# Two Mamba layers with a later RNN: reordered side work, three tiles for its products, one for the widened u

## The chip, the core and the metric

The kernel runs on one core of one Trainium2 chip. The engines are TensorE (PE; its weight loads are shown as PEld), VectorE (DVE), ScalarE (ACT), GpSimd (POOL) and SyncE (SP, which issues the DMA transfers). The metric is the device time in microseconds; lower is better. "Before" has a median of 2260.92 us over three runs.

## What is computed

The input x has 4096 tokens of 256 numbers. A first mixer is two Mamba layers with 512 channels and 16 states per channel, gated by a feed-forward net; a second mixer is a recurrent net, gated by a second feed-forward net. Cut to what matters here:

```python
def _mamba_block(x, norm_w, Win, conv_w, conv_b, Wx, Wdt, bdt, A_log, Dp, Wout):
    xn = x * rsqrt(mean(x * x) + EPS) * norm_w
    xc, z = split(einsum('bld,ed->ble', xn, Win), 2)
    xc = silu(causal_conv4(xc, conv_w) + conv_b)
    dt, Bm, Cm = split(einsum('ble,re->blr', xc, Wx), [64, 80])
    delta = softplus(einsum('blr,er->ble', dt, Wdt) + bdt)
    deltaA = exp(delta[..., None] * A)                       # A = -exp(A_log)
    BX = (delta * xc)[..., None] * Bm[:, :, None, :]
    hs = scan(deltaA, BX)                                    # h = deltaA * h + BX
    y = einsum('blen,bln->ble', hs, Cm) + Dp * xc
    return einsum('ble,de->bld', y * silu(z), Wout)

xn = layernorm(x); s = xn
for i in range(2): s = s + _mamba_block(s, ...)
x = x + s * silu(expert_1_of_ffn(xn))          # 256 -> 512 -> 256, relu
xn = layernorm(x)
x = x + rnn(xn) * silu(eight_experts(xn))      # tanh recurrence; expert c takes the tokens of chunk c, gelu
```

All of it is done in float32.

## The kernel before

**Units.** The tokens are cut into 8 chunks of 512. A *unit* is one Mamba layer on one chunk; `UNITS` lists 16 of them, layer 0 running one chunk ahead of layer 1: (0,0), (0,1), (1,0), (0,2), (1,1), and so on to (1,7). From unit 3 on, odd units up to 13 are layer 0 and even units are layer 1. In a unit the 512 channels times 16 states are 64 rows of work, called *steps* 0 to 63; a step is one scan over [128, 512]. Four steps make a *tile* (32 channels); the 16 tiles of a unit make four blocks of 16 steps, one for each 128 channels.

**The main chain, step by step.** SP copies a tile's delta to 128 partitions (`widen_delta`, tile `dx`, three buffers). ACT takes the exponential of it for each step into one of the three PSUM tiles of `PA` (`exp_`, line 1313); the exponential of step g waits until scan g-3 has ended. PE multiplies u = delta * xc by a 0/1 matrix, which spreads 32 channels over 128 partitions (`widen_u`, line 909, tile `UX`). DVE multiplies that by the B rows, two steps at a time (`bx_pair`, line 1405, `bx<-UX,brep`, three buffers), and runs the scan (line 1417, `ring<-PA,carry,bx`, 18 buffers). POOL multiplies the scanned rows by the C rows, two steps at a time (`weigh`, line 1743); PE sums over the states into `PY` (`sum_states`, line 921) after adding Dp * xc (`keep_skip`, line 914); DVE multiplies by silu(z) once per block (`gate`, line 1423). DVE's order is one `bx_pair` ahead of each two scans. `UX` has two PSUM tiles: the widened u of tile k goes into tile k % 2 and waits until the bx of tile k-2 are done.

**Side work.** Beside the steps, PE runs *jobs*, one after another in the order of `slot_jobs(s)`: of the unit itself `dl` (two of the four delta products) and `z`; of the unit before `out`; of the unit after (`head`) `trr` (transposes of the normalised x), `x`, `cv` (convolution), `dbc` (dt, B, C) and two `dl`; of the feed-forward nets `trn`, `f1`, `f2`, and after layer 1 `tr2`, `wi`, `h1`, `h2a`, `h2b`. All job outputs share the two PSUM tiles of `PD`, one after the other (`JOB[name] % BANKS`); a job opens its tile only when what stood in it has been taken out, by ACT in nearly all cases (`evict`) and by DVE for `out` (`add_out`, line 1471). `plan()` walks the jobs with a budget of PE work per step (`room`) and gives each the steps it is issued at (`STEPS`) and its end (`ENDS`). ACT's copies out stand three steps behind the end (`ACT_LAG`), and its long activations (*bursts*: silu of z, silu of the convolution, GELU, silu of the expert's output; each between two table loads) one step later still. DVE's and SP's side work is placed with `end(s, name, lag)`, the planned end plus a lag. The plan sets an order only; every engine runs its own list in order and waits on semaphores.

**The other parts that the change touches.** `ms_norm` makes a layer's normalised input: four squares with sums on ACT, a mean on DVE (`ms_root`), a power on POOL, four scalings on ACT; for an odd unit's head all of it stands at the start of that unit (steps 0 to 6). SP's side transfers of a unit are in `beside`; among its last ones are `store_g` and `store_g2` (the gates of the two feed-forward nets), which wait for the silu that ends even units. After them come, for the next unit, four `brep` loads (`load_b`, the B rows, released by the last `bx` that read the old ones), four `crep` loads (`load_c`, released by `weigh`) and, if the next unit is odd, `load_post`, which waits for `store_g` to have landed and overwrites `p1`; behind these stands the widening of the third tile of the next unit.

**The end.** After the 16 units the recurrent net runs 47 steps of PE and ACT over all chunks; it uses the two `UX` tiles in turn for its sums.

## Time and profile before

| | |
|---|---|
| median of three runs (lowest, highest) | 2260.92 us (2256.04, 2261.79) |
| the profiled execution's own time | 2258.57 us |
| its span, first to last instruction | 2256.8 us |
| busy in the span: DVE, PE, POOL, ACT | 1989.8, 1843.1, 1502.6, 1410.4 us |
| mean granted TensorE clock | 0.919 of full speed |
| first bx starts; last scan ends | 60.4 us; 2135.8 us |

The profile is of one execution. Busy time leaves out waiting; where a row of a view has brackets, they hold the time the engine stood idle ahead of the instruction and what ended that. Where instructions of one engine overlap by about a tenth of a microsecond, busy time counts the overlap once.

### The profile page before, as it was taken

How to read it: one execution, taken by the hardware profiler on the slowest of the kernel's cores; microseconds unless marked ns; L12 is line 12 of the kernel's file. 1: busy time of each engine (PE TensorE's matmuls, PEld its weight loads, DVE VectorE, ACT ScalarE, POOL GpSimd, SP SyncE). 2: the span in 40 equal slices, each digit the busy share in tenths (PEclk: the TensorE clock that was granted, in tenths of full speed). 3: DMA queues.
4: the chain of work that ended last, by engine and by line, in shares of the span. 5: the costliest groups of instructions: out<-in, count | busy, mean ns of one | idle time of the engine just before them, and what ended most of it. 6: DMA issues, size and time to landing. Idle time of an engine off the chain costs nothing. (4 is left out here: it accounts for less than half of the span.)

```text
span 2256.8 us, 24879 instructions
## 1 busy us (share of the span) xinstructions
PE 1843.1 (82%) x6578; PEld 881.2 (39%) x6578; DVE 1989.8 (88%) x1995; ACT 1410.4 (62%) x2167; POOL 1502.6 (67%) x1190
## 2 busy tenths in 40 slices
PE   6697769789897889878896898978898788766896
PEld 2343223334443344333433344433443334322475
DVE  0899999989998899898998899988998989999756
ACT  3666657657766676757766577656766576655431
POOL 0667787867766677776877577766777768686600
PEclk9898979889998999989998999989999899977899
DMA  3323232523234242333325232342423323142353
GB/s 115 81 72 91 65 101 71 156 69 112 65 111 146 61 142 84 105 107 103 93 82 162 68 113 72 102 146 61 142 84 104 108 62 103 28 134 66 127 165 116
DMA packets 110792, 225.47 MB, mean 100 GB/s; under 512 B 10478, under 2 KB 30702, under 8 KB 108860
## 3 DMA queue, kind: packets, MB, share of 16 engines
q1 hardware_dynamic: 110652, 223.87, 33.8%
q8 instruction: 56, 0.92, 0.2%
q14 instruction: 84, 0.69, 0.1%
HBM read 131.03 MB, written 25.69 MB: 69 GB/s over the span
## 5 line engine op out<-in xcount | busy, mean ns | idle before, releaser
L1417 DVE TENSOR_TENSOR_SCAN ring<-PA,carry,bx 128x512 f32<-128x512 f32 x1024 | 1260.4, 1273 | 92.2 <-ACT PA L1313 83.3
L1743 POOL TENSOR_TENSOR ring<-ring,crep 128x1024 f32<-128x1024 f32 x512 | 1208.0, 2359 | 40.9
L1313 ACT ACTIVATE PA<-dx,acol 128x512 f32<-128x512 f32 x1024 | 689.8, 686 | 530.9 <-DVE ring L1417 481.4
L1405 DVE TENSOR_TENSOR bx<-UX,brep 128x1024 f32<-128x1024 f32 x512 | 618.9, 1211 | 93.6 <-PE UX L909 71.1
L1740 POOL COPY carry<-ring 128x2 f32<-128x2 f32 x512 | 108.0, 211 | 457.6 <-DVE ring L1417 454.1
L909 PE MATMUL UX<-u,sel 128*128 128x512 f32 x512 | 284.0, 639 | 51.4 <-POOL u L1731 37.9
L921 PE MATMUL PY<-ring,gather 128*32 128x512 f32 x2048 | 268.8, 647 | 52.9 <-POOL ring L1743 52.9
L816 PE MATMUL PD<-xc,cdiag 128*128 128x512 f32 x512 | 258.3, 637 | 41.8 <-ACT xc L1217 32.3
L816 PE MATMUL PD<-xT,w 128*128 128x512 f32 x352 | 166.7, 606 | 16.6 <-ACT gb L1267 8.6
L827 PE MATMUL PD<-w,hid 128*128 128x256 f32 x704 | 175.4, 385 | 0.0
L816 PEld LDWEIGHTS PD<-xc,cdiag 128*128 128x128 f32 x512 | 102.0, 204 | 184.3 <-issue 184.2
L909 PEld LDWEIGHTS UX<-u,sel 128*128 128x128 f32 x512 | 96.1, 200 | 184.7 <-issue 143.8
L827 PE MATMUL PD<-woutT,zs 128*128 128x256 f32 x480 | 126.3, 425 | 40.6 <-ACT gb L1267 26.3
L816 PE MATMUL PD<-xrT,winx 128*128 128x512 f32 x256 | 133.8, 641 | 22.0 <-ACT xrT L1228 21.2
L827 PEld LDWEIGHTS PD<-w,hid 128*128 128x128 f32 x704 | 135.6, 193 | 38.0 <-issue 20.8
L1092 ACT ACT_TABLE_LOAD x112 | 143.7, 1283 | 2.7 <-PEq L1848 0.7
L921 PEld LDWEIGHTS PY<-ring,gather 128*32 128x32 f32 x2048 | 56.0, 114 | 225.9 <-issue 147.1
L816 PE MATMUL PD<-xrT,winz 128*128 128x512 f32 x256 | 124.8, 603 | 14.2 <-ACT soft L1145 4.8
L827 PEld LDWEIGHTS PD<-woutT,zs 128*128 128x128 f32 x480 | 103.2, 217 | 71.5 <-issue 38.4
L1750 POOL TENSOR_TENSOR delta<-delta,soft 128x512 f32<-128x512 f32 x64 | 81.3, 1271 | 68.1 <-ACT soft L1149 68.0
L816 PEld LDWEIGHTS PD<-xT,w 128*128 128x128 f32 x352 | 65.4, 192 | 110.8 <-issue 99.5
L914 PE MATMUL PY<-xc,ddiag 128*128 128x512 f32 x128 | 74.3, 666 | 29.8 <-DVE zs L1423 29.8
(147 smaller groups left out, 1681.3 us busy)
## 6 DMA issues: line engine op xcount, KB each, us to landing
dx<-delta SPq DMA_DIRECT2D x256, 256.0 KB, 4.2
brep<-bc_d SPq DMA_DIRECT2D x64, 256.0 KB, 3.8
crep<-bc_d SPq DMA_DIRECT2D x64, 256.0 KB, 3.7
cdiag<-in_cdiag SPq DMA_DIRECT2D x14, 1024.0 KB, 6.0
p<-in_L_attn_x SPq DMA_DIRECT2D x16, 512.0 KB, 4.9
w<-in_h1w SPq DMA_DIRECT2D x16, 512.0 KB, 5.3
w<-in_h2w SPq DMA_DIRECT2D x16, 512.0 KB, 6.4
winx<-in_winT SPq DMA_DIRECT2D x14, 512.0 KB, 4.7
```

The lines of the kernel that those rows point to most:

```text
L816: mm = pe.matmul(bank[0:n], w, x, start=(i == 0), stop=(i == len(parts) - 1))
L827: mm = pe.matmul(bank[:, j * DM:(j + 1) * DM], w, x, start=(i == 0), stop=(i == len(parts(t)) - 1))
L909: pe.matmul(UX[:, k % 2, :], sel[:, q, :], u[:, et % 2, :], start=True, stop=True).then_inc(S["ux_ok"], 1)
L914: pe.matmul(PY[:], ddiag[:, l, et, :], xc[:, xslot(e // ET, et), :], start=True, stop=True).then_inc(S["dd_ok"], 1)
L921: mm = pe.matmul(PY[CH * q:CH * q + CH, :], gather[:], ring[:, g % RING, :], start=False, stop=True, tile_position=(0, CH * q), skip_group ...
L1092: act.preload_act_table_set(name)
L1313: act.activation(PA[:, g % 3, :], dx[:, k % 3, :], ACT.Exp, scale=acol[:, layer(s), i:i + 1]).then_inc(S["a_ok"], 1)
L1405: dve.tensor_tensor(bx[:, pair % 3], UX[:, k % 2, :].unsqueeze(1).broadcast_to([P, 2, TC]), brep[:, h:h + 2, :], ALU.mult).then_inc(S["bx_ ...
L1417: dve.tensor_tensor_scan(ring[:, g % RING, :], PA[:, g % 3, :], bx[:, g // 2 % 3, g % 2, :], carry[:, layer(s), i:i + 1], ALU.mult, ALU.ad ...
L1740: pool.tensor_copy(carry[:, layer(s), 2 * p:2 * p + 2], ring[:, g:g + 2, TC - 1:TC].rearrange("p a b -> p (a b)")).then_inc(S["keep"], 1)
L1743: pool.tensor_tensor(ring[:, g:g + 2, :], ring[:, g:g + 2, :], crep[:, h:h + 2, :], ALU.mult).then_inc(S["mul"], 1)
L1750: pool.tensor_tensor(own, own, soft[:, e % 2, :], ALU.add).then_inc(S["delta_ok"], 1)
```

## The change

Seven things are changed.

1. `BANKS` goes from 2 to 3: the jobs' products have three PSUM tiles. `UX` goes from two PSUM tiles to one, so the widened u of tile k waits for both bx of tile k-1 (`bx_ok` 2k, before 2(k-1)).
2. DVE makes both bx of a tile back to back, behind the second scan of each tile and for the tile after it.
3. The jobs of units with a layer-0 head (even units) and of the other units without `near` (odd units) stand in another order: `out` and `z` come ahead of most of `x` and `cv`; in odd units `trr` and the first `x` open the unit and both `dl` of the head come ahead of `h2a`; in even units `h2b`'s second half goes from the middle to behind `cv`. `plan()` then gives other steps.
4. `ms_norm` of an odd unit's head is made in the unit before, at steps 30 to 36 (`early_norm`), with its DVE and POOL parts.
5. `store_g` and `store_g2` of a unit are issued behind the `brep` and `crep` loads of the next.
6. Other SP transfers of a unit get other lags, and `load_f2` stands later.
7. The recurrent net at the end uses `UX` and `PY` in turn.

The core of the diff:

```diff
-        trn = [(("trn", c, d), 1, 11) for d in range(DT)]
-        out = [dl[2], h2b[0], dl[3]] if late is not None else dl[2:]
-        out += rows_out + [z[0], trr[0], z[1], trr[1], z[2], x_head[0], z[3], x_head[1]] + (h2b[1:] if late is not None else [])
-        out += [x_head[2], conv[0], x_head[3], conv[1], trn[0], conv[2], trn[1], conv[3]]
...
+        out = [dl[2], dl[3], h2b[0]] + rows_out + z + trr + [trn[0]] + x_head + [conv[0], conv[1], conv[2], trn[1], conv[3], h2b[1]]
+        out += [(("dbc", head), 4, 36), f1[0], (("dl", head, 0), 1, 40), f1[1], f1[2], f1[3], (("dl", head, 1), 1, 46)]
+        out += [(("f2", c, 0), 5, 38), (("f2", c, 1), 5, 40)]
...
+    out = [dl[2], trr[0], trr[1], dl[3], x_head[0], rows_out[0], rows_out[1], z[0], z[1], z[2], z[3]]
+    out += [x_head[1], conv[0], x_head[2], conv[1], x_head[3], conv[2]]
...
+    return out + h1[:2] + dbc + h1[2:4] + heads + [(("h2a", post, h), 5, 38) for h in range(2)] + h1[4:]
...
-BANKS = 2
+BANKS = 3
...
-        UX = psum("UX", [P, 2, TC])
+        UX = psum("UX", [P, TC])
...
+        def step_bank(n):
+
+            return (UX, PY)[n % 2][:, 0:DT * NSEG]
...
-                if head is not None and layer(head) == 0:
-                    yield end(s, ("f2", chunk(head), 1), 6)
-                    store_g(chunk(head))
...
-                if late is not None:
-                    yield max(end(s, ("f2", chunk(head), 1), 6) if layer(head) == 0 else 0, 53)
-                    store_g2(late)
...
+                head, late = head_unit(s), late_chunk(s)
+                if head is not None and layer(head) == 0:
+                    store_g(chunk(head))
+                if late is not None:
+                    store_g2(late)
                 if s + 1 < NU and post_chunk(s + 1) is not None:
                     load_post(post_chunk(s + 1))
...
-                wait(pe, "bx_ok", 2 * (k - 1))
-                pe.matmul(UX[:, k % 2, :], sel[:, q, :], u[:, et % 2, :], start=True, stop=True).then_inc(S["ux_ok"], 1)
+                wait(pe, "bx_ok", 2 * k)
+                pe.matmul(UX[:], sel[:, q, :], u[:, et % 2, :], start=True, stop=True).then_inc(S["ux_ok"], 1)
...
-                    yield from ln1_apply(chunk(head), 17 if s == 0 else 11)
+                    yield from ln1_apply(chunk(head), 17 if s == 0 else 13)
+                if early_norm(s) is not None:
+                    yield from ms_norm(early_norm(s), 30)
...
                 for p in range(NP):
-                    if p + 1 < NP:
-                        bx_pair(NP * s + p + 1)
                     scan(s, 2 * p)
                     scan(s, 2 * p + 1)
+                    if p % 2 == 0 and NP * s + p + 2 < NP * NU:
+                        bx_pair(NP * s + p + 2)
+                        bx_pair(NP * s + p + 3)
```

What this does to the lists of three engines in odd unit 9 is shown by the order in which their instructions stand. First PE at the start of the unit (steps 1 to 10; `PD<-dbc,wdtT` is a `dl`, `PD<-ident,p` a `trr`, `PD<-xrT,winx` an `x`, `PD<-woutT,zs` an `out`, `PD<-xrT,winz` a `z`). Before:

```order
L816 MATMUL PD<-dbc,wdtT 128x512
L921 MATMUL PY<-ring,gather 32x512 x8
L909 MATMUL UX<-u,sel 128x512
L808 MATMUL PD<-ident,p 128x128 x4
L816 MATMUL PD<-dbc,wdtT 128x512
L808 MATMUL PD<-ident,p 128x128 x4
L816 MATMUL PD<-xrT,winx 128x512
L909 MATMUL UX<-u,sel 128x512
L816 MATMUL PD<-xrT,winx 128x512 x3
L827 MATMUL PD<-woutT,zs 128x256 x8
L816 MATMUL PD<-xrT,winx 128x512
```

Now:

```order
L815 MATMUL PD<-dbc,wdtT 128x512
L807 MATMUL PD<-ident,p 128x128 x4
L920 MATMUL PY<-ring,gather 32x512 x8
L908 MATMUL UX<-u,sel 128x512
L807 MATMUL PD<-ident,p 128x128 x4
L815 MATMUL PD<-dbc,wdtT 128x512
L815 MATMUL PD<-xrT,winx 128x512 x2
L826 MATMUL PD<-woutT,zs 128x256 x4
L908 MATMUL UX<-u,sel 128x512
L826 MATMUL PD<-woutT,zs 128x256 x12
L815 MATMUL PD<-xrT,winz 128x512 x2
```

The transposes stand ahead of the unit's first widened u, one `x` instead of three stands ahead of `out`, and the `z` follow at once.

Second ACT around the first GELU burst of the unit (`hid<-hid` between table loads; `PA<-dx,acol` are the steps' exponentials, `delta<-PD` and the `soft` rows are the softplus of a `dl`). Before:

```order
L1259 ACTIVATE hid<-PD,vecT 128x512 x2
L1313 ACTIVATE PA<-dx,acol 128x512 x2
L1259 ACTIVATE hid<-PD,vecT 128x512
L1313 ACTIVATE PA<-dx,acol 128x512
L1092 ACT_TABLE_LOAD
L1196 ACTIVATE hid<-hid 128x2048
L1092 ACT_TABLE_LOAD
L1313 ACTIVATE PA<-dx,acol 128x512 x2
L1233 COPY dbc<-PD 96x512
L1313 ACTIVATE PA<-dx,acol 128x512 x4
L1267 COPY gb<-PD 128x512
L1313 ACTIVATE PA<-dx,acol 128x512 x2
```

Now:

```order
L1258 ACTIVATE hid<-PD,vecT 128x512
L1142 ACTIVATE delta<-PD 128x512
L1144 ACTIVATE soft<-PD 128x512
L1146 ACTIVATE soft<-soft 128x512
L1148 ACTIVATE soft<-soft 128x512
L1314 ACTIVATE PA<-dx,acol 128x512
L1091 ACT_TABLE_LOAD
L1195 ACTIVATE hid<-hid 128x2048
L1091 ACT_TABLE_LOAD
L1314 ACTIVATE PA<-dx,acol 128x512
L1142 ACTIVATE delta<-PD 128x512
L1144 ACTIVATE soft<-PD 128x512
```

One softplus stands ahead of the burst with a single exponential between them, and another behind it, again after a single exponential; before they stood eight and eleven steps behind the burst.

Third DVE in the middle of the unit (`sm<-mv,sm` is the last small product that the normalisation ahead of `tr2` waits for). Before:

```order
L1405 TENSOR_TENSOR bx<-UX,brep 128x1024
L1417 SCALAR_TENSOR_TENSOR ring<-PA,carry,bx 128x512 x2
L1509 SCALAR_TENSOR_TENSOR sm<-mv,sm 128x4
L1405 TENSOR_TENSOR bx<-UX,brep 128x1024
L1417 SCALAR_TENSOR_TENSOR ring<-PA,carry,bx 128x512 x2
```

Now:

```order
L1418 SCALAR_TENSOR_TENSOR ring<-PA,carry,bx 128x512 x4
L1406 TENSOR_TENSOR bx<-UX,brep 128x1024 x2
L1424 TENSOR_TENSOR zs<-PY,zs 128x512
L1510 SCALAR_TENSOR_TENSOR sm<-mv,sm 128x4
L1418 SCALAR_TENSOR_TENSOR ring<-PA,carry,bx 128x512 x4
L1406 TENSOR_TENSOR bx<-UX,brep 128x1024 x2
```

The bx stand in twos with four scans between them, and the small product stands behind two bx and the gate.

## Rows read from the trace of the kernel before

**Rows 1.** waits of DVE: who waited for whom, us in total, times, longest

```profile
DVE ring L1417 <- ACT PA L1313: 83.3, 70, 7.2
DVE bx L1405 <- PE UX L909: 71.1, 18, 41.1
...
DVE bx L1405 <- DMA brep<-bc_d: 22.2, 9, 4.0
```

**Rows 2.** busy time by stretch, six odd units 3 to 13: sum and mean

```profile
sum 824.20, PE 681.88 PEld 303.99 DVE 726.22 ACT 529.86 POOL 566.75; mean PE 113.65 PEld 50.66 DVE 121.04 ACT 88.31 POOL 94.46
```

**Rows 3.** the same view, the six even units 2 to 12

```profile
sum 747.10, PE 641.51 PEld 309.13 DVE 716.59 ACT 513.99 POOL 558.16; mean PE 106.92 PEld 51.52 DVE 119.43 ACT 85.66 POOL 93.03
```

**Rows 4.** DVE in order of time, odd unit 9: start us, us, what, [idle <-by]

```profile
1219.45 2.55 DVE L1405 TENSOR_TENSOR bx<-UX,brep 128x1024 f32<-128x1024 f32 x2 [3.96 <-DMA brep<-bc_d]
...
1240.81 1.22 DVE L1405 TENSOR_TENSOR bx<-UX,brep 128x1024 f32<-128x1024 f32 x1 [1.85 <-PE UX L909]
...
1288.98 1.28 DVE L1417 TENSOR_TENSOR_SCAN ring<-PA,carry,bx 128x512 f32<-128x512 f32 x1 [1.98 <-ACT PA L1313]
```

**Rows 5.** PE in order of time, odd unit 9

```profile
1209.34 1.10 PE L909 MATMUL UX<-u,sel 128*128 128x512 f32 x2 [1.03 <-DVE bx L1405]
...
1222.15 1.10 PE L909 MATMUL UX<-u,sel 128*128 128x512 f32 x2 [1.52 <-DVE bx L1405]
1230.38 1.11 PE L808 MATMUL PD<-ident,p 128*128 128x128 f32 x4 [7.14 <-ACT p L1153]
...
1290.90 2.08 PE L914 MATMUL PY<-xc,ddiag 128*128 128x512 f32 x2 [4.96 <-DVE zs L1423]
```

**Rows 6.** ACT in order of time, odd unit 9: softplus, a normalisation, a GELU burst

```profile
1225.09 0.58 ACT L1143 ACTIVATE delta<-PD 128x512 f32<-128x512 f32 x1
...
1227.38 1.32 ACT L1313 ACTIVATE PA<-dx,acol 128x512 f32<-128x512 f32 x2
...
1277.75 2.08 ACT L1153 ACTIVATE p<-p,sm 128x256 f32<-128x256 f32 x4 [0.48 <-DVE sm L1509]
...
1351.28 1.28 ACT L1092 ACT_TABLE_LOAD   x1
...
1355.80 1.91 ACT L1313 ACTIVATE PA<-dx,acol 128x512 f32<-128x512 f32 x3
```

**Rows 7.** groups by line: count, busy us, mean ns of one, idle before

```profile
L1217 ACT ACTIVATE xc<-PD,vecT 128x512 f32<-128x512 f32 x64 | 43.5, 679 | 74.2 <-PE PD L816 74.2
```

**Rows 8.** the DMA queue in order of time, ends of units 8 and 9

```profile
1210.08 0.33 SPq L574 DMA_DIRECT2D g_d<-p  x1
...
1212.16 4.04 SPq L490 DMA_DIRECT2D brep<-bc_d  x4
...
1219.64 0.40 SPq L589 DMA_DIRECT2D p<-x_d  x1
...
1223.25 0.58 SPq L484 DMA_DIRECT2D dx<-delta  x1
...
1345.88 4.64 SPq L490 DMA_DIRECT2D brep<-bc_d  x4
```

**Rows 9.** DMA issues, 1216 to 1232 us: count, KB, us to landing

```profile
dx<-delta SPq DMA_DIRECT2D x1, 256.0 KB, 7.4
```

**Rows 10.** DVE in order of time, last steps of unit 9

```profile
1349.19 4.81 DVE L1417 TENSOR_TENSOR_SCAN ring<-PA,carry,bx 128x512 f32<-128x512 f32 x4
1353.91 2.34 DVE L1405 TENSOR_TENSOR bx<-UX,brep 128x1024 f32<-128x1024 f32 x2
```

**Rows 11.** waits of PE

```profile
PE PY L921 <- POOL ring L1743: 52.9, 17, 5.2
...
PE UX L909 <- DVE bx L1405: 13.2, 11, 3.7
```

**Rows 12.** DVE in order of time, even unit 8, the steps behind two bursts

```profile
1181.83 1.28 DVE L1417 TENSOR_TENSOR_SCAN ring<-PA,carry,bx 128x512 f32<-128x512 f32 x1 [2.37 <-ACT PA L1313]
...
1213.04 2.46 DVE L1417 TENSOR_TENSOR_SCAN ring<-PA,carry,bx 128x512 f32<-128x512 f32 x2 [1.48 <-ACT PA L1313]
```

More of the change, by code:

```diff
@@ L98, in near, with early_norm @@
     return head is not None and layer(head) == 1 and slot_of(0, chunk(head)) == s - 1
+def early_norm(s):
+    head = head_unit(s + 1) if s + 1 < NU else None
+    return head if head is not None and layer(head) == 1 and not near(s + 1) else None
 def slot_jobs(s):
@@ L143, in slot_jobs @@
-    if post is not None:
-        out += [(("h2a", post, 1), 5, 38)]
-    out += [(("dl", head, 1), 1, 44)]
-    if post is not None:
-        out += [(("h1", post, m), 2, 44) for m in range(4, 8)]
-    return out
+        trn = [(("trn", c, d), 1, 13) for d in range(DT)]
+        trr = [(name, n, 14) for name, n, _ in trr]
+        f1 = [(("f1", c, m), 2, 30) for m in range(MF)]
+        h2b = h2b if late is not None else [None, None]
+        out = [dl[2], dl[3], h2b[0]] + rows_out + z + trr + [trn[0]] + x_head + [conv[0], conv[1], conv[2], trn[1], conv[3], h2b[1]]
@@ new lines, in slot_jobs @@
+        out += [(("dbc", head), 4, 36), f1[0], (("dl", head, 0), 1, 40), f1[1], f1[2], f1[3], (("dl", head, 1), 1, 46)]
+        out += [(("f2", c, 0), 5, 38), (("f2", c, 1), 5, 40)]
+        return [one for one in out if one is not None]
+    trr = [(name, n, 1) for name, n, _ in trr]
+    x_head = [(name, n, 2) for name, n, _ in x_head]
+    out = [dl[2], trr[0], trr[1], dl[3], x_head[0], rows_out[0], rows_out[1], z[0], z[1], z[2], z[3]]
+    out += [x_head[1], conv[0], x_head[2], conv[1], x_head[3], conv[2]]
@@ L660, in beside @@
                 if changes(s + 1):
-                    yield end(s, ("z", s, ET - 1), 2)
+                    yield end(s, ("z", s, ET - 1), 5)
                     load_winz(s + 1)
+                if head is not None and layer(head) == 0 and chunk(head) >= 3:
+                    yield end(s, ("h2b", late, 1), 5)
+                    load_f2(chunk(head))
                 if changes(s + 2):
-                    yield end(s, ("x", s + 1, ET - 1), 2)
+                    yield end(s, ("x", s + 1, ET - 1), 5)
                     load_winx(s + 2)
@@ L1300, in norms @@
                 post, head = post_chunk(s), head_unit(s)
-                if head is not None and layer(head) == 1:
-                    yield from ms_norm(head, end(s, ("out", s - 1, 1), 5) if near(s) else 0)
+                if near(s):
+                    yield from ms_norm(head, end(s, ("out", s - 1, 1), 5))
                 if head is not None and layer(head) == 0:
-                    yield from ln1_apply(chunk(head), 17 if s == 0 else 11)
+                    yield from ln1_apply(chunk(head), 17 if s == 0 else 13)
+                if early_norm(s) is not None:
+                    yield from ms_norm(early_norm(s), 30)
                 if post is not None:
@@ L1513, in rest @@
                 post, head = post_chunk(s), head_unit(s)
-                if head is not None and layer(head) == 1 and not near(s):
-                    yield from ms_root(head, 1)
                 if head is not None and layer(head) == 0:
@@ L1521, in rest @@
                     yield from ms_root(head, end(s, ("out", s - 1, 1), 5))
+                if early_norm(s) is not None:
+                    yield from ms_root(early_norm(s), 30)
                 if post is not None:
@@ L1536, in _ @@
             bx_pair(0)
+            bx_pair(1)
             for s in range(NU):
@@ L1773, in roots @@
                     root(4, 14, "ln1_t3", "ln1_pow2", chunk(head) + 1)
-                if head is not None and layer(head) == 1:
-                    yield end(s, ("out", s - 1, 1), 7) if near(s) else 3
+                if near(s):
+                    yield end(s, ("out", s - 1, 1), 7)
                     root(10, 9, "ms_eps", "ms_pow", ms_count(head) + 1)
+                if early_norm(s) is not None:
+                    yield 32
+                    root(10, 9, "ms_eps", "ms_pow", ms_count(early_norm(s)) + 1)
                 if post is not None:
```

44 lines of the change are left out of this document (14 added, 30 removed).

## The prediction

> **What bounds the kernel now.** I began with who waits for whom on DVE [rows 1], because DVE is the engine with the least slack: in the odd units 3 to 13 a unit takes 824.20/6 = 137.4 us and DVE is busy in 121.0 of them [rows 2]; in the even units 2 to 12 it is 747.10/6 = 124.5 us with 119.4 busy [rows 3]. Neither the number nor the length of DVE's instructions changes, so the most that these twelve units can give is their idle time: 6 x 16.3 + 6 x 5.1 = 128 us. PE is busy in 113.7 and 106.9 us of them, POOL in 94.5 and 93.0, ACT in 88.3 and 85.7. PE is second, and near enough to matter.
>
> In an odd unit the order of time shows three kinds of wait [rows 4]: the first bx waits 3.96 us for the B rows, one bx 1.85 us for the widened u, and a scan 1.98 us for its exponential behind a burst. The first has its reason in the DMA queue: SP stands at `store_g` until 1210.08, and only behind it come the four `brep` issues, at 1212.16 [rows 8]. The second comes from PE, which stands 7.14 us until ACT has scaled the rows that it is to transpose [rows 5]; what follows on PE is late by that. Later PE stands another 4.96 us for a gate that DVE makes late because `z` came late [rows 5].
>
> **The tool for ACT.** The exponential of step g may start when scan g-3 has ended, and must end before scan g starts. Scans follow each other at (4.81 - 1.27)/3 = 1.18 us and bx at about 1.12 [rows 10]. From the end of scan g-3 to the start of scan g+1 DVE has three scans and two bx, in the old order and in the new: 3 x 1.18 + 2 x 1.12 - 0.1 (instructions overlap) = 5.7 us. ACT needs 0.1 to start, about 0.7 for an exponential, 1355.80 - 1351.28 = 4.52 for a burst, and 0.7 for the next exponential [rows 6]: 6.0. So every burst costs DVE at least 0.3 us, and whatever else stands beside it costs its own length (an eviction about 0.6, [rows 7]), until bx in the window pay for it. I tried this on two bursts of an even unit. At 1181.83 three exponentials (2.0), two evictions and a small copy (1.3) and the burst make 7.9 with the start, against 4 x 1.18 + 2 x 1.12 - 0.1 = 6.9: 1.1 us, where the trace has 2.37; at 1213.04, with one eviction, 7.3 against 6.9: 0.4, where it has 1.48 [rows 12]. On the z burst of rows 4, which has a normalisation of 2.08 and three evictions ahead of it [rows 6], it gives 12.2 - 10.3 = 1.9 for 1.98. The rest, 1.3, 1.0 and 0.1, on average 0.8, I put down to ACT waiting for a late product of PE.
>
> A rule speaks for a dearer burst. In the rows a table load takes 1.28 us, and the next exponential starts 4.52 us behind the first load's start, activation and second load included. The Trainium skill (ScalarE: Activation LUTs, What ACT_TABLE_LOAD costs) adds a drain of about 1.38 us to each load; by that a burst would take 7.3 us as an estimate, and whoever priced the 42 bursts of the new order with it would come out 116 us above the sum below, slower than before. The trace disagrees, and its 4.52 is used.
>
> **Odd units, part by part.**
> - `early_norm` takes the scalings from the unit's start, so the 7.14 us of PE go, and with them the wait for the widened u. `out` and `z` come earlier, the gate too, and PE's 4.96 us go. What is late next is ACT.
> - `store_g` behind `brep`: without the store, the four `brep` issues start at 1345.88 at the end of unit 9, and the two bx at 1353.91 wait for nothing [rows 8, 10]. The last of the four is issued by 1345.88 + 4.64 = 1350.52 and used by the second bx, at about 1355.0. In the new order each pair of `brep` loads has 1.12 + 4 x 1.18 = 5.8 us from its release to its use, the first 2.4 us less than now, the second as much as now: enough, or short by 1 us at most. The 3.96 us go. But `load_post` must now wait for the store to land behind `crep`: I put its issue 7.1 us behind the last scan's end (an estimate: POOL's last product releases the last `crep` loads about 3 us behind that scan, then four short issues, then some 3 us for the store to land), where it was 1219.64 - (1213.04 + 2.46) = 4.1 [rows 8, 12], and the widening of the third tile 3.6 us later, as now (1223.25 - 1219.64, [rows 8]). Its landing took 7.4 us in the crowd [rows 9]; with the `crep` loads out of the way I take about 4.3, so 15 us behind the last scan. Step 8's exponential is then ready at 15.8; DVE would be there at 8 x 1.18 + 4 x 1.12 + 0.6 for the gate = 14.5. New wait: 1.4 us (0 to 4).
> - The z burst, now at step 19 behind four evictions: 0.4. The scaling of the second norm (2.08 us, [rows 6]) waits for a product that stands behind two bx and a gate: 0.45. The convolution's burst: 0.55. The second GELU: 0.35.
> - The first GELU. Ahead of it stand an eviction and one softplus, behind one exponential another softplus. A softplus chain is 1227.38 - 1225.09 = 2.29 us [rows 6]. From the end of scan 42 to the start of scan 48 DVE has 5 x 1.18 + 2 x 1.12 - 0.1 = 8.0 us; ACT has 0.1 + four exponentials 2.7 + 0.6 + 2 x 2.29 + 4.52 = 12.5. New wait: 4.4 us, the largest single term.
>
> Together 7.55 us. With 0.8 for each of four bursts as late products it is 10.75, against 16.3: 5.6 us saved, 33.5 us in six units.
>
> **Even units.** They take over the four squares and four scalings (some 4.2 us of ACT), at steps with few other jobs: nothing. The first norm's eight scalings (2 x 2.08) at step 13 and four evictions ahead of the z burst: from the end of scan 10 to the start of scan 20 DVE has 15.6 us, ACT 16.3: 0.7. The convolution's burst has a gate and two bx in its window: 0. The last burst as now, 0.45. With 3 x 0.8 that is 3.55, against 5.1: 9 us in six units.
>
> **Elsewhere.** Of the 22.2 us that bx waited for `brep` [rows 1] the odd units 5 to 13 hold about 18.5; most of the other 3.7, in unit 1, goes by the same move: 3. Prologue and recurrent net: the same instructions in the same chain, 0.
>
> **One tile for the widened u.** PE may start the next widening when both bx are done, and must end it within four scans, 4.7 us; a widening takes 1.1 [rows 5]. PE waited for bx 11 times before, 13.2 us in all [rows 11]; it is mostly behind DVE, not ahead. I count nothing, because a wait there takes lead from PE, not time from DVE, as long as its jobs fit; the third rival is the case where they don't. Three tiles in `PD` for that: PE gets ahead of ACT's evictions by one job more, which is in the 0.8 above.
>
> **The sum.** 33.5 + 9 + 3 = 45.5 us from the profiled execution's 2258.57: 2213. The median lies 2.35 us above that execution: **2215 us**.
>
> **Rivals.**
> 1. *PE is in time.* With three tiles and no stall at the start no product is late, and the 0.8 vanish: odd 16.3 - 7.55 = 8.8, even 5.1 - 1.15 = 3.9, with 3: 79 us, 2182. For it: the stalls of rows 5 go. Against: PE's load stays, and it still has DVE's pace to keep in steps 17 to 46.
> 2. *Clumps eat it.* If each of the seven bursts of a pair brings 1.3 us as the dearest of rows 12, and the third tile's dx comes at the upper end (4 instead of 1.4), the units give 6 x 1.0 + 0 and unit 1 gives 3: 2252, and a little more makes it no change. For it: bx in twos leave four scans in a row, in which ACT must deliver every 1.18 us.
> 3. *Lockstep (slower).* With one `UX` PE can't work ahead: it stands at every widening until DVE has read the tile twice. Two of its waits there now are 1.03 and 1.52 us [rows 5]. PE's mean busy time is (113.7 + 106.9)/2 = 110.3 of 130.9 us a unit, and it waits 52.9/16 = 3.3 us a unit for POOL [rows 11]. That leaves (130.9 - 113.6)/16 = 1.08 us a tile; with more than that on average at each widening the unit becomes longer than now. Halfway between the two waits, 1.28, it is 134.1 us: 12 x 3.2 = 38 us more, 2299. Against: PE came late, not early, at most tiles of the middle of a unit.
>
> The Trainium skill (PSUM — Partial Sum Buffer, Summary: rules for kernel authors) says to read PSUM in another bank than the one that a matmul is writing; with one `UX` that means strict turns, which is what `bx_ok` enforces, and by it rival 3 would hold. The trace has 13.2 us of such turns; no run here shows more yet.
>
> **Chances.** The forecast (2195 to 2240) 0.60, rival 1 0.14, rival 2 0.11, rival 3 0.15. A measurement of this kernel can tell about 0.3%, 7 us, from no change. Faster by more than that: the forecast, rival 1 and a small part of rival 2, 0.76; within it 0.09; slower 0.15. The range leaves out rival 3 and the very end of rival 1: 2182 to 2262.
>
> **What would show it.** Right: odd units of about 132 us and even ones of about 123; no bx waiting for `brep`; PE's first transpose of an odd unit without its wait for ACT; a wait of the scans at steps 47 and 48 of odd units of about 4 us in all behind ACT; one of 1 to 2 us at step 8 behind dx. Wrong: bx waiting for the widened u in most tiles (rival 3), or scans waiting 2 us and more at every burst (rival 2).

## The result, and the profile after

The changed kernel takes **2217.85 us** (2216.86 to 2222.41) where the kernel before took 2259.44: a ratio of **0.9821** (0.9801 to 0.9841). The median lies 2.85 us above the 2215 that was forecast. Its profiled execution took 2217.78 us with a span of 2216.0 (4.8 us above the 2213 of the sum). The span is cut here at the end of each unit's last scan (us):

| stretch | before | after | difference | forecast |
|---|---|---|---|---|
| units 0 and 1 | 308.9 | 315.2 | +6.3 | -3 |
| even units 2 to 12 | 747.0 | 733.6 | -13.4 | -9 |
| odd units 3 to 13 | 824.3 | 788.9 | -35.4 | -33.5 |
| units 14, 15 and tail | 376.5 | 378.3 | +1.8 | 0 |

So the total is near, but the parts are not all where they were put. Who waits for whom on DVE, to be read beside [rows 1]:

```profile
DVE ring L1418 <- ACT PA L1314: 85.0, 73, 7.5
DVE bx L1406 <- PE UX L908: 56.6, 9, 41.3
...
DVE ring L1418 <- PE PY L920: 6.6, 9, 1.3
...
DVE bx L1406 <- DMA brep<-bc_d: 3.0, 1, 3.0
```

The 22.2 us behind the B rows are down to 3.0, one wait in unit 2; of the 56.6 for the widened u 47.7 lie in unit 0. ACT's exponentials are now nearly all that the middle of the program waits for. Busy time of the six odd and the six even units (first and second line, beside [rows 2] and [rows 3]):

```profile
sum 788.90, PE 670.93 PEld 302.09 DVE 731.00 ACT 529.12 POOL 555.02; mean PE 111.82 PEld 50.35 DVE 121.83 ACT 88.19 POOL 92.50
sum 733.70, PE 638.71 PEld 309.79 DVE 718.20 ACT 514.31 POOL 560.80; mean PE 106.45 PEld 51.63 DVE 119.70 ACT 85.72 POOL 93.47
```

An odd unit takes 131.5 us with DVE idle for 9.7, an even one 122.3 with 2.6 (121.3 without unit 2). DVE in order of time, every wait over 0.2 us of unit 9 but one (0.54 us at step 52 behind PE's state sums; beside [rows 4]):

```profile
1218.26 2.46 DVE L1418 TENSOR_TENSOR_SCAN ring<-PA,carry,bx 128x512 f32<-128x512 f32 x2 [2.77 <-ACT PA L1314]
...
1245.86 2.46 DVE L1418 TENSOR_TENSOR_SCAN ring<-PA,carry,bx 128x512 f32<-128x512 f32 x2 [0.26 <-ACT PA L1314]
...
1254.83 2.47 DVE L1418 TENSOR_TENSOR_SCAN ring<-PA,carry,bx 128x512 f32<-128x512 f32 x2 [0.35 <-ACT PA L1314]
...
1275.31 3.63 DVE L1418 TENSOR_TENSOR_SCAN ring<-PA,carry,bx 128x512 f32<-128x512 f32 x3 [0.65 <-ACT PA L1314]
...
1299.47 1.28 DVE L1418 TENSOR_TENSOR_SCAN ring<-PA,carry,bx 128x512 f32<-128x512 f32 x1 [2.57 <-ACT PA L1314]
1302.38 2.46 DVE L1418 TENSOR_TENSOR_SCAN ring<-PA,carry,bx 128x512 f32<-128x512 f32 x2 [1.62 <-ACT PA L1314]
...
1329.48 3.63 DVE L1418 TENSOR_TENSOR_SCAN ring<-PA,carry,bx 128x512 f32<-128x512 f32 x3 [0.28 <-ACT PA L1314]
```

These are, in turn: step 8 behind dx (2.77 to 5.23 in the six units, 3.78 on average), the z burst, the second norm, the convolution's burst, the first GELU between its two softplus (2.57 + 1.62 in every odd unit), the second GELU. ACT in order of time around the first GELU, beside [rows 6]:

```profile
1291.24 0.59 ACT L1142 ACTIVATE delta<-PD 128x512 f32<-128x512 f32 x1
...
1293.54 0.67 ACT L1314 ACTIVATE PA<-dx,acol 128x512 f32<-128x512 f32 x1
1294.23 1.28 ACT L1091 ACT_TABLE_LOAD   x1
...
1298.75 0.69 ACT L1314 ACTIVATE PA<-dx,acol 128x512 f32<-128x512 f32 x1
1299.38 0.58 ACT L1142 ACTIVATE delta<-PD 128x512 f32<-128x512 f32 x1
...
1301.67 1.90 ACT L1314 ACTIVATE PA<-dx,acol 128x512 f32<-128x512 f32 x3
```

Between 1291.24 and 1301.67, 10.4 us, ACT delivers two exponentials; DVE, at 1.18 us a scan and 1.12 a bx, would have used six by estimate (6 x 1.18 + 3 x 1.12 = 10.4). A burst is again 1298.75 - 1294.23 = 4.52 us. The DMA queue (beside [rows 8]), and ACT's exponential for step 8:

```profile
1204.89 0.59 SPq L575 DMA_DIRECT2D g_d<-p  x1
...
1208.61 0.32 SPq L590 DMA_DIRECT2D p<-x_d  x1
...
1211.15 0.55 SPq L485 DMA_DIRECT2D dx<-delta  x1
```

```profile
1217.53 1.30 ACT L1314 ACTIVATE PA<-dx,acol 128x512 f32<-128x512 f32 x2 [4.26 <-DMA dx<-delta]
```

SP stands behind `g_d` until it has landed, then issues five loads of half a megabyte or less, and only then the third tile's dx. That lands 6.4 us later (1211.15 to 1217.51), and ACT has stood 4.26 us for it. In the six odd units this landing took 6.4 to 8.4 us; in the kernel before 7.4 to 8.8. Waits of PE, beside [rows 11], and its first transpose of unit 9, beside the 7.14 us of [rows 5]:

```profile
PE UX L908 <- DVE bx L1406: 171.2, 59, 6.9
PE PD L807 <- ACT p L1152: 36.9, 5, 14.6
...
PE PY L920 <- POOL ring L1744: 16.9, 10, 3.2
```

```profile
1205.30 0.60 PE L807 MATMUL PD<-ident,p 128*128 128x128 f32 x4
```

PE's waits have changed sides: it stands above all at the single tile for the widened u (171.2 us for 13.2). In odd units it also stands for the first GELU (4.98 us in unit 9) and for one eviction of the convolution (2.49).

### The profile page after: what moved, and what is told of

Same layout as the page of the kernel before. It is cut to its first block, busy times and chain, and to the rows that moved or that the text cites. A ratio compares the mean times of both kernels' runs of the same rounds, so it can differ in the third digit from the quotient of the medians.

```text
span 2216.0 us, 24895 instructions
## 1 busy us (share of the span) xinstructions
PE 1840.4 (83%) x6578; PEld 883.0 (40%) x6578; DVE 1995.8 (90%) x1995; ACT 1407.5 (64%) x2167; POOL 1491.5 (67%) x1190
## 4 chain that ended last, share of the span: by engine, by line
DVE 33%; PE 28%; issue 17%; ACT 12%; DMA 5%; POOL 3%; SPq 2%; DVEq 1%; ACTq 0%; POOLq 0%
DVE ring L1418 21%; PE PD L815 12%; DVE bx L1406 8%; PE PD L826 4%; DMA dx<-delta 4%; PE PY L920 3%; ACT PA L1314 3%; PE UX L908 3%; ACT L1091 2%; POOL ring L1744 2%; DMA g_d<-p 1%; DVE zs L1424 1%; PE UX L1032 1%; ACT zs L1131 1%; PE PY L1032 1%
## 5 line engine op out<-in xcount | busy, mean ns | idle before, releaser
L1418 DVE TENSOR_TENSOR_SCAN ring<-PA,carry,bx 128x512 f32<-128x512 f32 x1024 | 1241.5, 1267 | 93.1 <-ACT PA L1314 85.0
L1406 DVE TENSOR_TENSOR bx<-UX,brep 128x1024 f32<-128x1024 f32 x512 | 597.5, 1210 | 59.7 <-PE UX L908 56.6
L908 PE MATMUL UX<-u,sel 128*128 128x512 f32 x512 | 313.3, 697 | 175.8 <-DVE bx L1406 171.2
L1741 POOL COPY carry<-ring 128x2 f32<-128x2 f32 x512 | 101.9, 199 | 409.0 <-DVE ring L1418 408.7
L815 PE MATMUL PD<-xc,cdiag 128*128 128x512 f32 x512 | 240.4, 605 | 1.9 <-ACT xc L1209 1.9
L826 PE MATMUL PD<-w,hid 128*128 128x256 f32 x704 | 183.0, 400 | 0.0
L815 PE MATMUL PD<-xT,w 128*128 128x512 f32 x352 | 162.1, 598 | 2.7 <-ACT gb L1266 2.7
L826 PEld LDWEIGHTS PD<-w,hid 128*128 128x128 f32 x704 | 140.9, 202 | 42.7 <-issue 22.6
L815 PE MATMUL PD<-xrT,winx 128*128 128x512 f32 x256 | 131.0, 642 | 27.4 <-ACT xrT L1227 15.2
L920 PEld LDWEIGHTS PY<-ring,gather 128*32 128x32 f32 x2048 | 56.6, 116 | 194.4 <-issue 160.9
L826 PEld LDWEIGHTS PD<-woutT,zs 128*128 128x128 f32 x480 | 98.0, 206 | 63.0 <-DVE zs L1424 39.8
L815 PEld LDWEIGHTS PD<-xrT,winx 128*128 128x128 f32 x256 | 49.4, 202 | 103.1 <-issue 87.1
```

What stands on the lines that cost most here:

```text
L815: mm = pe.matmul(bank[0:n], w, x, start=(i == 0), stop=(i == len(parts) - 1))
L826: mm = pe.matmul(bank[:, j * DM:(j + 1) * DM], w, x, start=(i == 0), stop=(i == len(parts(t)) - 1))
L908: pe.matmul(UX[:], sel[:, q, :], u[:, et % 2, :], start=True, stop=True).then_inc(S["ux_ok"], 1)
L920: mm = pe.matmul(PY[CH * q:CH * q + CH, :], gather[:], ring[:, g % RING, :], start=False, stop=True, tile_position=(0, CH * q), skip_group ...
L1406: dve.tensor_tensor(bx[:, pair % 3], UX[:].unsqueeze(1).broadcast_to([P, 2, TC]), brep[:, h:h + 2, :], ALU.mult).then_inc(S["bx_ok"], 1)
L1418: dve.tensor_tensor_scan(ring[:, g % RING, :], PA[:, g % 3, :], bx[:, g // 2 % 3, g % 2, :], carry[:, layer(s), i:i + 1], ALU.mult, ALU.ad ...
```

## Experiments

Every ratio is against the kernel before on the same chip. Where two experiments are subtracted they can stem from different chips, on which the kernel before had medians of 2258.32 to 2260.68 us, and each ratio has an interval of about 0.002 either way: such a difference is good to some 6 us. Times by unit are of one execution each. There are four questions: what the two largest waits that are left are worth, what the moved stores and the early norm brought, and how banks, bx in twos and order stand to each other.

### The first GELU's neighbours (e1_heads)

```diff
-    return out + h1[:2] + dbc + h1[2:4] + heads + [... h2a 0, h2a 1] + h1[4:]
+    return out + h1[:2] + dbc + h1[2:4] + [h2a[0], heads[0], h2a[1], heads[1]] + h1[4:]
```

> The kernel after, with the two softplus of the next unit (dl 0 and dl 1) put back behind h2a 0 and h2a 1 in the odd units, so that none stands beside the first GELU. Theory (clump): in the kernel after, the scans at steps 47 and 48 of each odd unit 3 to 13 wait 2.57 + 1.62 = 4.19 us, because ACT makes a softplus, the GELU with its two table loads and another softplus with two exponentials between them. Apart from each other each costs 0.3 to 0.6: 4.19 becomes about 0.6, 3.6 us in each of six units, 22 us: 2196, 0.972 of the time of before. Rival (given back): PE now makes dl 0 and dl 1 behind products that wait for the GELU, both come late, and the same microseconds stand at steps 52 to 63 or at the next unit's start: 2218, 0.982.

2211.54 us, 0.9782 (0.9761 to 0.9802). The wait named went for the most part: at steps 47 and 48 the odd units wait 0.27 to 1.5 us where it was 4.19. But the units are only 0.7 us shorter (785.0 for 788.9 in six). The rival has most of it: 0.5 us more at step 52, 0.8 more at step 8, and at step 62 bx now waits 1.3 to 1.6 us for the B rows. Waits of SP in unit 9, steps 52 to 60, and its queue:

```profile
SPq L411 <- ACT PA L1315: 4.9, 1, 4.9
```

```profile
1312.42 6.03 SPq L486 DMA_DIRECT2D dx<-delta  x2
1318.54 3.10 SPq L492 DMA_DIRECT2D brep<-bc_d  x4
```

The second softplus now stands at step 56 and makes ACT's next exponentials late. SP waits for those at the unit's last widening of delta, and the four loads of B rows stand behind it.

### dx ahead of the stores (e2_dx), and both (e3_both)

```diff
                     for h in range(2):
                         load_c(s + 1, h)
+                if s + 1 < NU and early_dx(s + 1):
+                    widen_delta(NCT * (s + 1) + 2)
...
                     store_g(chunk(head))
```

(`early_dx` names the units with post work, the odd ones from 3 to 15; in them the loop leaves that widening out.)

> The kernel after, with the widening of delta's third tile of a unit with post work (3, 5 ... 15) issued on SP behind the crep loads and ahead of store_g, store_g2 and load_post, where it stood behind them. Theory (queue order): the scan at step 8 waits 4.24, 3.95, 3.18, 2.77, 5.23, 3.31 us in units 3 to 13 (22.7 in all) and 1.45 in unit 15, because SP stands at the landing of store_g; ahead of it dx is there in time and 22 to 24 us go: 2195, 0.971 of before. Rival (traffic): dx lands late because the B and C rows and the store share the DMA engines with it, wherever it is issued; half of the wait stays: 2207, 0.977. Or p1 and p2, which now come later by one issue, are missed at step 12: 2215.

2193.55 us, 0.9714 (0.9697 to 0.973): as queue order says. In SP's queue at the start of unit 9 dx is now issued first:

```profile
1190.00 0.55 SPq L485 DMA_DIRECT2D dx<-delta  x1
1190.59 0.59 SPq L575 DMA_DIRECT2D g_d<-p  x1
```

No scan at step 8 of units 3 to 15 waits 0.2 us any more; step 12 waits up to 0.55 in two units. Odd units: 128.0 us. Right behind the `crep` loads, and ahead of the stores and the five loads, dx lands in 4.4 to 5.8 us.

> The kernel after with both edits: softplus apart from the first GELU, and the third tile's widening ahead of the stores. Theory: the two waits stand at different places of an odd unit and neither hides the other, so the gains add up: 22 + 23 = 45 us, 2173, 0.962 of before; odd units then at about 124 us, of which DVE is busy in 121. Rival: with DVE nearer to its own pace PE becomes the bound (113 us of work in a unit and one tile for the widened u), and bx waits for UX take back half: 2195, 0.972.

2182.27 us, 0.9662 (0.9646 to 0.9678). Between the two: odd units take 126.6 us. What holds them isn't the tile for the widened u but the 1.3 us and more for the B rows, now in all six, up to 1.6 at step 48 behind ACT, and 0.3 to 1.4 at step 52, mostly behind PE's state sums. By the medians the edit of e1 is worth 11 us with the dx wait out of the way and 6 without it; that the two differ isn't shown, as each is good to some 6 us only.

### SP's order once more (e9_queue)

The kernel of e3_both and (the four `load_b` issues go from their old place ahead of `load_c`):

```diff
                 for ct in range(NCT):
                     upto(4 * ct + 3)
+                    if ct == NCT - 1 and s + 1 < NU:
+                        for h in range(2):
+                            load_b(s + 1, h)
                     ... widen_delta(NCT * s + ct + 2)
...
-                    yield end(s, ("h1", post, 3), 1)
+                    yield end(s, ("h1", post, 3), 2)
                     load_h1(post, 1)
```

> e3_both with two moves in SP's order: the four brep loads of the next unit ahead of the unit's last widening of delta (that widening waits for exponentials of steps 56 to 59, which the second softplus now makes late), and load_h1 of the second half one step later, behind the widening of tile 12. Theory (SP's order makes the waits that were left): brep's 1.3 us at step 62 of six odd units go (8 us), a third of the 2.8 in unit 2 goes, and the 0.8 to 1.6 at step 48 of units 3, 5, 9 go (3.5): 2170, 0.961 of before. Rival: brep is late because its four issues and landings take 5 us from the last bx, whoever stands ahead: no change, 2182, 0.966. Rival: the next unit's second tile of dx comes late instead (step 4): 2180.

2176.82 us, 0.9629 (0.961 to 0.9649), the fastest kernel here. The time lies between the theory and its rivals. The waits at step 62 and 48 are gone (0.3 us is left in one unit), that of unit 2 too; step 63 now waits 0.3 to 0.7 behind ACT, and odd units take 124.8 us, with 3 of idle time. SP's queue at the end of unit 9:

```profile
1287.16 0.54 SPq L486 DMA_DIRECT2D dx<-delta  x1
1291.91 2.46 SPq L492 DMA_DIRECT2D brep<-bc_d  x4
1294.46 0.55 SPq L486 DMA_DIRECT2D dx<-delta  x1
```

The six odd units gain 10.3 us of the 11.5 expected; the whole gains 5.5, because units 0 and 1 were 3.5 us longer in this execution and the stretch from unit 14 on 2.7.

### The stores in their old place (e6_store_old)

```diff
+                    yield end(s, ("f2", chunk(head), 1), 6)
+                    store_g(chunk(head))
...
-                if head is not None and layer(head) == 0:
-                    store_g(chunk(head))
```

(The first place is in SP's lane of jobs, ahead of the unit's end; the second behind `load_c`. `store_g2` goes likewise.)

> The kernel after with store_g and store_g2 back in their old place, ahead of the unit's end and so ahead of the brep loads. By the traces the move exchanged one wait for another: brep 3.9 us at the start of odd units 5 to 13 and 3.7 in unit 1 for 3.8 us behind dx at step 8. Theory (exchange): brep's 3.5 to 4 us come back in five or six units and step 8's wait goes to below 1: 2213 to 2222, 0.980 to 0.984, the same as after. Prediction as it stood (3.96 for 1.4): 15 us slower than after: 2233, 0.988. Third: with bx in twos brep is wanted 2.4 us earlier, so that its wait is 6 us rather than 3.9: 2231.

2217.92 us, 0.9812 (0.9793 to 0.9831): an exchange. Odd units fall to 128.7 us (-2.8), because dx isn't held up; even units rise to 124.7 (+3.4), with bx waiting 2.9 to 3.3 us for the B rows at step 62. The move of the stores alone brought nothing; with dx ahead of them (e2_dx) the two moves bring 24 us.

### The norm at its old place (e7_norm_old, e11_dx_norm_old)

```diff
-                if near(s):
-                    yield from ms_norm(head, end(s, ("out", s - 1, 1), 5))
+                if head is not None and layer(head) == 1:
+                    yield from ms_norm(head, end(s, ("out", s - 1, 1), 5) if near(s) else 0)
...
-                if early_norm(s) is not None:
-                    yield from ms_norm(early_norm(s), 30)
```

(DVE's and POOL's roots alike.)

> The kernel after with the norm of the next unit of layer 1 at the start of its own unit again, as before, not a unit earlier. Theory (the norm's stall matters): PE stands some 7 us in the first third of each odd unit again, bx waits for UX by about 2 and scans by another 2 to 3 at the z burst, and with it the squares and scalings stand ahead of the bursts: 5 us in each of six units, 30 us: 2248, 0.995. Rival (the third bank and the order of the jobs absorb it, since out and z no longer depend on it): within 5 us of after, 0.982 to 0.984. Rival (single UX makes it dearer): 7 and more a unit: 2260, 1.0.

2230.69 us, 0.9872 (0.9854 to 0.989): 13 us more than after. PE's stall is back, and it is a scan that pays, not bx: PE, then DVE, unit 9.

```profile
1212.81 1.12 PE L807 MATMUL PD<-ident,p 128*128 128x128 f32 x4 [5.40 <-ACT p L1152]
```

```profile
1216.02 2.66 DVE L1416 TENSOR_TENSOR_SCAN ring<-PA,carry,bx 128x512 f32<-128x512 f32 x2 [6.15 <-PE PY L920]
```

The state sums of PE stand behind the transposes, and the scan at step 4 waits 5.7 to 6.3 us for room in the ring. The wait at step 8 is then gone, since dx lands meanwhile: an odd unit is 2.8 us longer, not 6.

> e2_dx (third tile's widening ahead of the stores) with the norm at the start of its own unit, as in e7_norm_old. Theory (the two waits lie behind one another: in e7 the scans stand 5.7 to 6.2 us at step 4 for PE, which stands for the norm, and meanwhile dx of step 8 lands): with the old norm the earlier widening brings nothing: 2230, as e7, 0.986 to 0.988; against e2 the early norm is then worth 36 us, not 13. Rival (the waits add up): 2230 - 24 = 2206, 0.976.

2229.68 us, 0.9867 (0.985 to 0.9883), as e7. By the medians the earlier dx is worth 24 us with the early norm and nothing without it; the early norm some 36 with the early dx and some 13 without it.

### Banks, bx in twos and order (e4, e5, e8, e10, e12)

The change puts three things together: the new order (jobs, norm, stores), the banks (three for products, one for u), and bx in twos. `plan()` counts the product tiles as well (`free = [0.0] * BANKS`), so a run with other banks also has jobs at other steps: 169 of the 494 planned jobs in the new order, 282 in the old one. Only before against e10, e4 against e12 and e8 against after differ in the twos and nothing else. The pieces, as undone on the kernel after (for e5 and e10 the same is put into the kernel before): first the banks, then bx.

```diff
-BANKS = 3
+BANKS = 2
-        UX = psum("UX", [P, TC])
+        UX = psum("UX", [P, 2, TC])
...
-                wait(pe, "bx_ok", 2 * k)
+                wait(pe, "bx_ok", 2 * (k - 1))
...
+                    if p + 1 < NP:
+                        bx_pair(NP * s + p + 1)
                     scan(s, 2 * p)
                     scan(s, 2 * p + 1)
-                    if p % 2 == 0 and NP * s + p + 2 < NP * NU:
-                        bx_pair(NP * s + p + 2)
-                        bx_pair(NP * s + p + 3)
```

The new order with the old banks, bx in twos:

> The kernel after with the PSUM banks as before: two for the widened u, two for the side products; the new order of units, jobs, loads and bx in twos stays. Theory of the prediction (the 0.8 us per burst was a product that came late for want of a bank): with two banks the late products come back, 0.8 for each of four bursts of an odd and three of an even unit, 33 us; units 0 to 2 and 14, in which bx waits for the single UX, give back about 10: 2240, 0.991 of before. Rival (it was the order): the products were late because PE stood 7.14 us for the norm and 4.96 for the gate; with these gone the third bank is worth nothing in the middle, and the second UX gives units 0 to 2 and 14 their 10 us back: 2208, 0.977. Third (lockstep costs in the middle too): 2190 and less.

The old order with the new banks and bx in twos:

> The kernel before with the banks of the change alone: three for the side products, one for the widened u, both bx of a tile back to back; order of units' jobs, norm, loads and stores as before. Behind e4_two_ux (new order, old banks: 1.0005 of before). Theory A (the third bank carries the gain, in any order): what goes are the waits for PE's late products, bx for UX at tiles 3 and 9 of odd units (1.85 + 2.3), p for PD (2.7) and the two bursts of even units (2.37 + 1.48, down to 0.8 together): 6.9 x 6 + 3 x 6 = 59, less some 10 in units 0 to 2, 14 and the tail: 2210, 0.979. Theory B (the two belong together): PE still stands 7 us for the norm, and with a single UX no tile covers it; brep stays at 3.9: about 0.99 to 1.00. Rival 3 of the prediction (lockstep): 1.018 and more.

The new order and banks, bx alternating:

> The kernel after with one bx ahead of every two scans, as before, on the single UX; banks and order as in after. The tile is then free for PE only for two scans (2.4 us) instead of four (4.7), and a widening takes 1.1. Theory (lead): PE, in its order among products of 0.9 to 1.2, comes 0.3 to 0.6 us late at most tiles: 256 x 0.3 to 0.6 = 77 to 150 us: 2295 to 2370, 1.015 to 1.05. Rival (PE waits at the widening anyway, so it is there when the tile comes free): within 0.5% of after, 0.98 to 0.985.

The old order and banks, bx in twos:

> The kernel before with nothing changed but that both bx of a tile are made back to back, behind every fourth scan; two UX tiles, two PD tiles, old order. e5_banks_only (1.027) has this, the single UX and the third PD. Theory (the single tile is what costs there): with two tiles bx in twos changes little: brep is wanted two scans earlier, ACT must deliver four exponentials in a row; up to 1.5 us in each of twelve units: 2259 to 2277, 1.000 to 1.008. Rival (twos cost it): 1.02 and more, and e5's loss is not the tile's.

The new order alone:

> The new order alone: after with two UX and two PD tiles and one bx ahead of every two scans, as before; what is left of the change is the order of the jobs, the early norm and the moved stores. It is the missing case beside before (1), twos alone (1.040), twos and banks in the old order (1.027), the new order with twos on the old banks (1.0005) and the new order with the new banks and bx alternating (0.999). Theory (a third PD tile is what the order lacks, since e4 showed PE standing 42.6 us for ACT's evictions of conv): those waits stay and the time is within 0.5% of e4: 2249 to 2271, 0.995 to 1.005. Rival (in the new order too the twos cost on two tiles what they cost in the old one): 2200 or less, 0.974; then the banks would be worth nothing without the twos and the twos nothing without the banks. Between them, 2230 (0.987), both hold in part.

| order | banks | bx | run | us | ratio (interval) | odd | even 4 to 12 | units 0 to 2 |
|---|---|---|---|---|---|---|---|---|
| old | 2 + 2 | alternating | before | 2259.44 | 1 | 137.4 | 124.9 | 431.2 |
| old | 2 + 2 | twos | e10 | 2351.24 | 1.0404 (1.0384 to 1.0424) | 140.3 | 136.9 | 445.0 |
| old | 3 + 1 | twos | e5 | 2322.01 | 1.0274 (1.0257 to 1.0291) | 140.1 | 132.2 | 440.2 |
| new | 2 + 2 | twos | e4 | 2260.93 | 1.0005 (0.9995 to 1.0016) | 136.6 | 125.4 | 433.8 |
| new | 3 + 1 | alternating | e8 | 2259.00 | 0.9994 (0.9985 to 1.0004) | 134.2 | 125.2 | 442.5 |
| new | 3 + 1 | twos | after | 2217.85 | 0.9821 (0.9801 to 0.9841) | 131.5 | 121.3 | 442.5 |
| new | 2 + 2 | alternating | e12 | 2219.88 | 0.9837 (0.982 to 0.9855) | 134.1 | 121.4 | 427.7 |

The theory missed on all five: e4 (21 us above it) and e8 (36 below) lie outside its rivals too, e5 and e10 came out as their dear rivals, e12 nearest to the case between. And e5 has rival 3's figure but not its mechanism, for with two tiles for u (e10) it is dearer still. The last line is the surprise: **the new order alone does what the whole change does**. In the new order the banks, with the steps planned for them, cost some 39 us without the twos (e8 against e12) and the twos some 41 without the banks (e4 against e12); by the ratios 35 and 38. Together they cost nothing that can be measured. By stretches that zero is two larger numbers: 2.6 us less in each of six odd units, 14.8 us more in units 0 to 2 (after and the runs that leave these units alone, e1 to e3, took 437 to 443 us for them, so 10 to 15 more than e12). In the old order the twos cost 92 us, and the banks give back 29 of them.

Where it goes, by rows. e4: PE with two product tiles stands for ACT's evictions of the convolution, and bx for PE (PE, then DVE, unit 9; in e12 it is 4.6 to 6.0 us there, and bx waits 0.7 to 2.0):

```profile
1275.48 3.67 PE L815 MATMUL PD<-xc,cdiag 128*128 128x512 f32 x4 [7.09 <-ACT xc L1216]
```

```profile
1280.05 2.36 DVE L1406 TENSOR_TENSOR bx<-UX,brep 128x1024 f32<-128x1024 f32 x2 [2.82 <-PE UX L908]
```

e8: waits of PE and of DVE over the whole span; PE stands at the single tile nearly twice as long as in after, and its state sums come late 42 times:

```profile
PE UX L908 <- DVE bx L1406: 319.4, 135, 8.8
```

```profile
DVE ring L1418 <- PE PY L920: 28.6, 42, 2.2
```

Waits are not all of it. Against after, DVE's instructions in the twelve units 2 to 13 take 17 us longer in e8, of 36 us that these units lose. Two small operations make 15 of the 17: L1447 (0.15 us in after, 1.49 in e8) in even units and L1510 (1.03 and 2.27) in odd ones. Both now end with a product of POOL (DVE, then POOL, unit 9; the last section has more):

```profile
1271.82 2.25 DVE L1510 SCALAR_TENSOR_TENSOR sm<-mv,sm 128x4 f32<-128x4 f32 x1
```

```profile
1271.71 2.35 POOL L1744 TENSOR_TENSOR ring<-ring,crep 128x1024 f32<-128x1024 f32 x1
```

e10: bx in twos want the B rows two scans earlier, while SP still stands at `store_g` (SP, then DVE, end of unit 8). 3.96 us of [rows 4] have become 8.29, in every even unit from 4 on:

```profile
1260.70 0.33 SPq L574 DMA_DIRECT2D g_d<-p  x1
...
1262.77 4.09 SPq L490 DMA_DIRECT2D brep<-bc_d  x4
```

```profile
1269.34 2.55 DVE L1405 TENSOR_TENSOR bx<-UX,brep 128x1024 f32<-128x1024 f32 x2 [8.29 <-DMA brep<-bc_d]
```

e5: waits of DVE. With the norm, the gate and the stores in their old places PE stalls, and bx waits for the widened u at tiles 3, 8 and 9 of the odd units (3.70, 1.62 and 2.29 us in unit 9). The single tile isn't the reason: with two tiles (e10) the same places wait 1.99, 2.25 and 2.19:

```profile
DVE ring L1421 <- ACT PA L1317: 114.9, 81, 6.5
DVE bx L1409 <- PE UX L913: 108.4, 32, 42.3
```

## Why the prediction was right, and where not

- **The time and the odd units.** 2215 against 2217.85; 33.5 us saved against 35.4. PE's 7.14 and 4.96 us went as said, and so did the waits of the odd units for the B rows and for the widened u.
- **The tool for ACT** gave five of the waits: first GELU 4.4 (4.19 measured in every odd unit), z burst 0.4 (0.26), second norm 0.45 (0.35), convolution 0.55 (0.37 to 0.65), second GELU 0.35 (0.28). Its windows count scans, bx and ACT's own work, and that was enough. That the clump makes this wait is shown by e1, where most of it goes with the clump. The time that it is worth is another matter: 0.7 us of an odd unit, 1.4 with the dx wait out of the way (e2 to e3).
- **0.8 us per burst for a late product: failed.** Hardly any came: 4 x 0.8 in odd and 3 x 0.8 in even units, 33.6 us in all, were put in for nothing. I had read the rest of two bursts of the kernel before [rows 12] as a property of bursts. It isn't, and the third product tile isn't needed to be rid of it: e12 has the old two product tiles, and its even units 4 to 12 wait 1.4 to 2.5 us in all. With the same two tiles and the same steps but bx in twos (e4) they wait 5.3 to 5.7. For the even units 4 to 12 rival 1 was the better description: it forecast 3.9 us saved in each, and 3.6 came.
- **Step 8 behind dx: mis-sized.** 1.4 us (0 to 4) was forecast, 3.78 came. The issue stood where it was put (10.2 us behind the last scan in unit 9, 10.7 forecast); its landing took 6.4 to 8.4 us and not 4.3. The prediction took the `crep` loads for the crowd that made it long before. e2 shows otherwise: with dx right behind these loads, and ahead of the stores and the five loads, it lands in 4.4 to 5.8. The wait cost 6 x 2.4 = 14 us more than forecast, and with it the move of the stores brought nothing (e6).
- **"One tile for the widened u: 0": right as a sum, wrong as a reason.** Against e12 the banks with bx in twos gain 15 us in the odd units and lose 15 in units 0 to 2. Unit 1's 3 us are there in e12 (116.1 us for 121.1), and gone in after (122.5). Of the 15 us in the odd units 7 are L1510 again, 2.19 us in e12 for 1.03.
- **"The length of DVE's instructions doesn't change": wrong by 6 us** (below): 121.8 us busy in an odd unit for 121.0, 119.7 in an even one for 119.4.
- **Rival 3** did not come. PE stood 171.2 us at the tile, 171.2/256 = 0.67 a tile, under the 1.08 from which it decides; in the twelve units 2 to 13 it was 107.2/192 = 0.56. e8 brings PE to the edge: 319.4/256 = 1.25 over the span, but 208.8/192 = 1.09 in the twelve units for which the 1.08 was worked out. Such a unit then takes 129.9 us on average, still under the 130.9 of before; the rival's working gives 113.6 + 16 x 1.09 = 131.0. e8 loses 41 us against after, but how much of it is these turns isn't shown, as 17 us are longer instructions of DVE. The Trainium skill's rule that stood beside it (PSUM — Partial Sum Buffer, Summary: rules for kernel authors) isn't tested by any run, since `bx_ok` enforces the turns in all; PE stood 171.2 us for them.
- **Rival 2** came by half: the third tile's dx was near its upper end (3.78 us, 4 in the rival), but away from the first GELU a burst waits 0.26 to 0.65 us in odd units, not 1.3 and more.

So the forecast holds by a sum in which misses stand against each other. The late products put in 33.6 us that did not come. Left out were 14.3 us at step 8, 6.4 in DVE's instructions, 9.3 in units 0 and 1, some 6 in unit 2 (127.3 us for 121.3 in the even units behind it) and 1.8 at the end: 38 in all. That the two nearly cancel is luck; what the prediction had right is where most of the waits of the odd units go, and what waits next. What stays open: why PE, in the new order with two tiles of each kind, comes later with bx in twos than alternating (e4 against e12). The rows show that it waits longer for ACT (42.6 us for 31.1) and POOL (75.5 for 63.2), not what begins it. That units 0 to 2 lose by the banks is shown by e8 against e12 (442.5 for 427.7). Whether it is the single tile, the third product tile or the steps that `plan()` gives for them wasn't tried by itself.

## What to carry to other kernels

An issue queue that waits on semaphores is a resource like an engine: list for each transfer what stands ahead of it and what that waits for; here two edits of SP's order (e2, e9) were worth more than half of what the whole change brought. A wait that is taken away is worth what is late next, so measure edits in pairs: the early dx is worth 24 us or 0, the early norm 36 or 13; banks and twos each cost nearly 40 alone and nothing together. And where a change has a reordering and a resource swap, try the reordering alone before paying for the swap.
